# One decoder layer on eight cores: the prologue's order of work changed, its rotation moved to GpSimd, its shift products in fp32r, and two heads' maximum products in the two row halves of TensorE

## The chip, the cores and the metric

One Trainium2 chip, eight NeuronCores, one program on all eight; each core works on one sequence of the batch and they exchange nothing. The metric is the device time of the slowest core, in microseconds (us), as the median of several executions.

## The reference, cut to what matters

```python
x = x + self_attention(layernorm(x))             # 16 heads of 16, causal, 256 positions
x = x + cross_attention(layernorm(x), ctx)       # 16 heads, 1601 context rows of 64
x = x + ffn(layernorm(x))                        # 256 -> 1024 -> 256, quantised weights and activations

def cross_attention(h, kv_c):                    # latent form
    q_big   = (h @ Wq.T per head) @ w_kc_q[h]
    kv_rope = kv_c * cos + rotate_half(kv_c) * sin
    scores  = (q_big @ W_qr[h]) . (kv_rope @ W_kr[h])
    out     = softmax(scores) @ kv_rope @ w_kc_kv[h] @ Wo
```

## The kernel before, in words

Per core: 256 queries, 256 model columns, 16 heads. Since `q_r . k_r` is bilinear, the kernel folds the weights of each pair of heads first. `fold_b` multiplies `W_qr` with `w_kc_q`, `fold_c` the result with `W_kr`, `fold_m` that with `Wq`, `m_transposes` turns it: `M` takes a normalised row straight to the 64 context columns (`queries`). `fold_n` joins `w_kc_kv` with `Wo` into `N`.

The program has two parts. The **loop** runs over 52 score tiles (4 groups of 512 query columns by 13 tiles of keys). A tile's score products are L1186 (fp32r high halves) and L1187 (low halves with the row of shifts), and L1197 multiplies the exponentials with the values. Before a group's first score its row maxima must be known. They come from 32 **unit** products a group (L1165: 128 queries of one head by 402 keys), each read out of its PSUM bank by one VectorE `tensor_reduce` (L711), then `neg_max`, `shift_transposes` (L1172) and the copies `shift_rows` on ScalarE. The units of groups 1 to 3 run inside the loop; those of group 0 run ahead of it.

The **prologue** is all that stands ahead of the loop: layer norm, self-attention of query tiles 0 and 1, the folds, the rotation of the context (`rope_sin`, `rope_cos` on VectorE, L623 to L631, then a copy on GpSimd, L408), the transposed keys, group 0's queries and units. In the self-attention, `max_scores` (L963, L971) computes scores with queries on partitions, `head_max` (L643) takes maxima, `attention_shifts` (L1008) transposes them, `shift_transposed` copies them to `a_nmT`, `key_scores` (L982, L991) computes the scores again with keys on partitions, and `key_shifts` (L999) adds the shifts to them by a product of ones with `a_nmT`; `exps` (L468), `sums` (L1021), `att_v` (L1037), `att_out` (L1121) and `residual` (L696) follow.

The order is written out by hand for every engine; each engine works through its own queue strictly. The eight PSUM banks have an equally fixed order of users (`use`, `fill`): an item waits until the bank's user before it has been read out. `full[bank]` and `free[bank]` are the semaphores. SyncE issues all loads in one order: x tile 0, wk, wq, the mask of the queries, x tile 1, wv, context, sin, cos, W_qr and w_kc_q (first half), W_kr, wo, Wq (first half), then the second halves, w_kc_kv and Wo. TensorE starts with ten `keep_warm` products.

Group 0's unit uses 64 of the 128 rows of the array, one head after the other:

```python
rows = slice(0, P if g else DC)                  # DC = 64
pe.matmul(bank(*name)[:, 0:CH], QA[g % 2][rows, s, blk * P:(blk + 1) * P], K1[rows, ks:ks + CH], start=True, stop=True)
```

Of the kernel before, what the change touches and what calls it, by code (L numbers as in the profile page):

```python
# [23 lines left out]
F32 = mybir.dt.float32  # L24
# [7 lines left out]
P = 128  # L32
# [81 lines left out]
for _b, _x in ((7, ("x1T", 0)), (7, ("q", 0)), (6, ("k", 0)), (7, ("v", 0)),):  # L114
    use(_b, *_x)
fill(0, 0)
fill(1, 4)
for _b, _x in ((3, ("nmT", 0)), (2, ("K", 3)), (1, ("K", 1)), (0, ("K", 0)), (2, ("K", 2)), (1, ("B", 0)), (7, ("asum", 0)), (6, ("C", 0, 0)),
              (1, ("C", 0, 1)), (5, ("x1T", 1)), (4, ("att", 0)), (7, ("MT", 0)), (4, ("k", 1)), (7, ("B", 1)), (4, ("op", 0)), (5, ("q", 1)),):
    use(_b, *_x)  # L120
fill(3, 0)
for _b, _x in ((7, ("x2T", 0)), (4, ("C", 1, 0)), (5, ("C", 1, 1)), (7, ("MT", 1)), (5, ("MT", 3)),):
    use(_b, *_x)
fill(2, 0)
for _b, _x in ((5, ("M", 0)), (7, ("M", 1)), (4, ("MT", 2)), (7, ("qp", 0)), (4, ("nmT", 1)), (4, ("M", 2)),):
    use(_b, *_x)
fill(4, 0)
for _b, _x in ((4, ("u", 0, 4, 0, 0)), (5, ("u", 0, 4, 0, 1)), (6, ("u", 0, 4, 1, 0)), (4, ("u", 0, 4, 1, 1)), (7, ("u", 0, 5, 0, 0)),
# [26 lines left out]
ring_use("nm", 0)  # L155
# [26 lines left out]
def decoder(nc, a):  # L182

    with ExitStack() as ctx:
# [10 lines left out]
        ones = sb("ones", [P, P])  # L195
# [80 lines left out]
        names = ("qmask", "x0", "x1", "wk", "wq", "wv", "wo", "ctx", "cos", "sin", "kcq0", "kcq1", "wqr0", "wqr1", "wkr", "Wq0", "Wq1", "kckv", "Wo",  # L276
# [7 lines left out]
        rope_mul, rope_done, kv_dup = sem("rope_mul"), sem("rope_done"), sem("kv_dup")  # L284
# [42 lines left out]
        def _(sp):  # L327
# [12 lines left out]
            load("qmask", qmask[:, :], a["qmask"])  # L340
# [29 lines left out]
        def _(pool):  # L370
# [5 lines left out]
            pool.wait_ge(const, 5)  # L376
# [18 lines left out]

            rstd("a0")
            rstd("a1")
# [5 lines left out]
            pool.memset(vs[:, :, :, :], 0.0).then_inc(const2, 1)  # L403
            pool.wait_ge(const2, 5)
            pool.memset(K2[DC:DC + 1, :].bitcast(F32), 1.0).then_inc(const2, 1)
            pool.wait_ge(const2, 6)
            pool.wait_ge(rope_done, 1)
            pool.tensor_copy(kv[:, :, DC:2 * DC], kv[:, :, 0:DC]).then_inc(kv_dup, 1)  # L408
            rstd("b0")
            rstd("b1")  # L410
            def quantise(m, part, half):

                raw = ff_raw[m % 2][:, half * 1024:(half + 1) * 1024]
                if part == 0:
# [27 lines left out]
        def _(act):  # L442
# [104 lines left out]
            keys_high(3)  # L547
            keys_high(0)
            exps(1, 0)
            exps(1, 1)  # L550
            evac_use(Bs[:, 0:4, :], bank("B", 0).rearrange("p (l k) -> p l k", l=4), "B", 0)
            evac_use(CTs[:, 1, 0:4, :], bank("C", 0, 1)[:, 0:4 * DC].rearrange("p (l c) -> p l c", l=4), "C", 0, 1)
            evac_use(CTs[:, 0, 0:4, :], bank("C", 0, 0)[:, 0:4 * DC].rearrange("p (l c) -> p l c", l=4), "C", 0, 0)
            evac_use(*halves(x1T[:, :, own_cols(1)], "x1T", 1))
            evac_use(MT[:, 0:2, :], bank("MT", 0).rearrange("p (l d) -> p l d", l=2), "MT", 0)
            evac_use(*halves(kT[:, :, own_cols(1)], "k", 1))
            evac_use(*halves(x2T[:, :, own_cols(0)], "x2T", 0))
            evac_use(CTs[:, 0, 4:8, :], bank("C", 1, 0)[:, 0:4 * DC].rearrange("p (l c) -> p l c", l=4), "C", 1, 0)
            evac_use(M[:, 0, 0:512], bank("M", 0), "M", 0)
            evac_use(M[:, 1, 0:512], bank("M", 1), "M", 1)  # L560
            evac_use(MT[:, 4:6, :], bank("MT", 2).rearrange("p (l d) -> p l d", l=2), "MT", 2)
            query_high(0)
            query_copy(0)
            exps(4, 0)
            exps(4, 1)
            evac_use(M[:, 1, 512:1024], bank("M", 3), "M", 3)
            evac_use(N[:, 2:4, :], bank("N", 1).rearrange("p (l o) -> p l o", l=2), "N", 1)
            evac_use(N[:, 4:6, :], bank("N", 2).rearrange("p (l o) -> p l o", l=2), "N", 2)
            query_high(1)
            query_copy(1)  # L570
            exps(5, 0)
            exps(5, 1)
            evac_use(N[:, 6:8, :], bank("N", 3).rearrange("p (l o) -> p l o", l=2), "N", 3)
# [38 lines left out]
        def _(dve):  # L612
# [5 lines left out]
            def rope_sin():  # L618

                H = DC // 2  # L620
                dve.wait_ge(loaded["ctx"], 16)
                dve.wait_ge(loaded["sin"], 16)
                dve.tensor_tensor(kv[:, :, 0:H], kv_in[:, :, H:DC], sin[:, :, 0:H], ALU.mult)  # L623
                dve.tensor_tensor(kv[:, :, H:DC], kv_in[:, :, 0:H], sin[:, :, H:DC], ALU.mult).then_inc(rope_mul, 1)

            def rope_cos():
                dve.wait_ge(loaded["cos"], 16)
                dve.wait_ge(rope_mul, 1)
                dve.tensor_tensor(kv_in[:, :, :], kv_in[:, :, :], cos[:, :, :], ALU.mult).then_inc(rope_mul, 1)
                dve.wait_ge(rope_mul, 2)  # L630
                dve.tensor_tensor(kv[:, :, 0:DC], kv[:, :, 0:DC], kv_in[:, :, :], ALU.add).then_inc(rope_done, 1)  # L631

            def head_max(n, half):
                tt, part = min(n, 1), max(n - 2, 0)
                dve.wait_ge(f_full[n], half + 1)
                if tt and half == 0:
                    wait_full(dve, "nmT", 0)
                if tt == half == 0:
# [30 lines left out]
            def shift_transposed(tt):  # L669
                if tt:  # L670
                    dve.wait_ge(f_full[1], 2)
                evac_use(a_nmT, bank("nmT", tt), "nmT", tt)
# [7 lines left out]
            def q_out(tt):  # L680
                dve.wait_ge(loaded["qmask"], 16)
# [160 lines left out]

            dve.wait_ge(loaded["x0"], 16)
# [4 lines left out]
            q_out(0)  # L848
            norm_apply("a1", x_in[:, 1, :], xn[:, 1, :])
            evac_use(*halves(kT[:, :, own_cols(0)], "k", 0))  # L850
            rope_sin()
            values_out(0)
            rope_cos()
            head_max(0, 0)
            head_max(0, 1)
            shift_transposed(0)
            keys_high(1)
            key_low(3)
            key_low(1)
            key_low(0)  # L860
            keys_high(2)
            key_low(2)
            sums_inverse(0)
            attended(0)
            residual(0)
            freed(dve, "op", 0)
            norm_stats("b0", x1[:, 0, :])
            q_out(1)
            evac_use(Bs[:, 4:8, :], bank("B", 1).rearrange("p (l k) -> p l k", l=4), "B", 1)
            norm_apply("b0", x1[:, 0, :], xn2[:, 0, :])  # L870
            head_max(3, 0)
            evac_use(CTs[:, 1, 4:8, :], bank("C", 1, 1)[:, 0:4 * DC].rearrange("p (l c) -> p l c", l=4), "C", 1, 1)
            head_max(3, 1)
            evac_use(MT[:, 2:4, :], bank("MT", 1).rearrange("p (l d) -> p l d", l=2), "MT", 1)
            evac_use(MT[:, 6:8, :], bank("MT", 3).rearrange("p (l d) -> p l d", l=2), "MT", 3)
            head_max(2, 0)
            head_max(2, 1)
            shift_transposed(1)
            evac_use(M[:, 0, 512:1024], bank("M", 2), "M", 2)
            query_low(0)  # L880
            unit(0, 4, 0)
            unit(0, 4, 1)
            unit(0, 5, 0)
            unit(0, 5, 1)
            unit(0, 6, 0)
            unit(0, 6, 1)
            unit(0, 7, 0)
            unit(0, 7, 1)
            evac_use(N[:, 0:2, :], bank("N", 0).rearrange("p (l o) -> p l o", l=2), "N", 0)
            unit(0, 2, 0)  # L890
# [595 lines left out]
```

## Time and profile before

| | us |
|---|---|
| median of 3 runs (246.29 to 246.99) | 246.46 |
| the profiled execution: device time | 248.48 |
| its span on the slowest core (core 3) | 246.7 |
| the other cores' spans | 241.5 to 245.7 |
| core 3: first product of the loop (L1186) | 81.27 |

A span runs from a core's first instruction to its last. The device time of the profiled execution is 1.8 us above the slowest span. Times of a timeline are counted from the start of the span. `xN` counts instructions; one fp32 `matmul` of the program shows as two of them, one in fp32r or bf16 as one.

### The profile page before, as it was taken

The page shows a single profiled execution, that of the slowest core. Times are in us where ns is not written, and L with a number is a line of the kernel's source. Part 1 is how long each engine was busy: PE and PEld are TensorE (multiplying, and loading weights), DVE is VectorE, ACT ScalarE, POOL GpSimd, SP SyncE. Part 2 cuts the span into 40 slices and gives each one's busy share as a digit, 9 for nine tenths or more (in the row PEclk, how much of TensorE's full clock was granted, in tenths as well). Part 3 has the DMA queues.
Part 4 walks back from the last instruction along what each step waited for, and adds up shares of the span by engine and source line. Part 5 has one row for each costly group of instructions (what it writes and reads, how often), then busy time and mean ns, then how long its engine had stood idle before and what let it go on. Part 6 is the DMA issues. An engine that isn't in the chain of part 4 may idle for free.

```text
span 246.7 us, 3529 instructions; the slowest of 8 cores (241.5 to 246.7 us)
## 1 busy us (share of the span) xinstructions
PE 225.1 (91%) x1373; PEld 140.5 (57%) x1373; DVE 156.3 (63%) x272; ACT 100.9 (41%) x121; POOL 101.9 (41%) x77
## 2 busy tenths in 40 slices
PE   7747999998999899999899999899997899999983
PEld 6524775755756565555556646555645345446852
DVE  1366527588567788632497647897658169458764
ACT  2001511260162376438437448673353474630120
POOL 4420000000000105999939999707999921610100
PEclk9995999995899999999999999999999999999999
DMA  6999990000000800000001300000000000000000
GB/s 120 283 242 283 283 371 35 3 1 3 0 0 8 335 0 3 0 1 0 3 0 23 149 1 3 0 0 0 3 0 0 0 0 3 0 0 0 3 23 21
DMA packets 3792, 13.56 MB, mean 55 GB/s; under 512 B 576, under 2 KB 1088, under 8 KB 3008
## 3 DMA queue, kind: packets, MB, share of 16 engines
q1 hardware_dynamic: 3776, 13.34, 18.2%
q8 instruction: 11, 0.18, 0.4%
q14 instruction: 5, 0.04, 0.1%
HBM read 13.08 MB, written 0.26 MB: 54 GB/s over the span
## 4 chain that ended last, share of the span: by engine, by line
PE 80%; DVE 8%; DMA 5%; issue 3%; ACT 2%; SPq 1%; ACTq 0%; DVEq 0%
PE psum L1197 19%; PE psum L1165 12%; PE psum L1186 10%; PE psum L1187 9%; DMA rope_room<-in_cos 5%; PE psum L1142 3%; PE psum L1111 2%; PE psum L1231 2%; PE psum L999 2%; PE psum L1061 2%; PE psum L1088 2%; DVE vs L745 1%; SPq L329 1%; PE psum L1276 1%; PE psum L1037 1%
## 5 line engine op out<-in xcount | busy, mean ns | idle before, releaser
L427 POOL TENSOR_TENSOR fold_room<-fold_room 128x1024 f32<-128x1024 f32 (+1 forms) x33 | 78.3, 2373 | 41.0 <-DVE fold_room L734 32.3
L711 DVE TENSOR_REDUCE pmax<-psum 128x1 f32<-128x402 f32 x128 | 66.4, 570 | 22.0 <-PE psum L1165 22.0
L509 ACT ACTIVATE fold_room<-psum 128x1024 f32<-128x1024 f32 (+1 forms) x52 | 52.4, 1024 | 56.1 <-PE psum L1187 56.1
L1197 PE MATMUL psum<-fold_room,kv 128*64 128x512 f32 (+1 forms) x208 | 50.8, 605 | 1.4 <-ACT rope_room L444 1.4
L1186 PE MATMUL psum<-QA,K 128*128 128x512 f32 (+1 forms) x104 | 42.1, 405 | 1.5 <-DVE x L696 0.8
L1187 PE MATMUL psum<-QM,K 65*128 65x512 f32 (+1 forms) x104 | 41.1, 395 | 0.0
L1165 PE MATMUL psum<-K,QA 128*128 128x402 f32 (+1 forms) x128 | 36.4, 373 | 1.9 <-issue 1.0
L1165 PEld LDWEIGHTS psum<-K,QA 128*128 128x128 f32 (+1 forms) x128 | 22.3, 188 | 18.3 <-issue 10.3
L1186 PEld LDWEIGHTS psum<-QA,K 128*128 128x128 f32 (+1 forms) x104 | 19.3, 185 | 12.6 <-issue 7.7
L1197 PEld LDWEIGHTS psum<-fold_room,kv 128*64 128x64 f32 (+1 forms) x208 | 12.6, 136 | 24.1 <-issue 18.2
L388 POOL TENSOR_SCALAR ve_b<-mv_b 128x1 f32<-128x1 f32 x2 | 0.4, 221 | 62.1 <-DVE mv_b L616 62.1
L1187 PEld LDWEIGHTS psum<-QM,K 65*128 65x128 f32 (+1 forms) x104 | 19.3, 186 | 2.9
L745 DVE RECIPROCAL vs<-psum 128x256 f32<-128x256 f32 x6 | 10.5, 1754 | 6.8 <-PE psum L1206 6.8
L734 DVE TENSOR_TENSOR fold_room<-fold_room 128x1024 f32<-128x1024 f32 x9 | 11.0, 1221 | 3.0 <-POOL fold_room L427 2.6
L1276 PE MATMUL psum<-ones 128*128 128x128 f32 x70 | 10.2, 313 | 1.5 <-POOL ones L375 1.5
L1276 PEld LDWEIGHTS psum<-ones 128*128 128x128 f32 x70 | 10.0, 228 | 1.7 <-POOL ones L375 1.5
L701 DVE TENSOR_TENSOR QA<-psum,QA 64x512 fp32r<-64x512 f32 x8 | 5.5, 689 | 7.5 <-ACT QA L444 7.4
L1231 PE MATMUL psum<-N,qk_room 128*128 128x256 f32 x32 | 7.6, 385 | 1.7 <-DVE qk_room L750 1.7
L643 DVE TENSOR_REDUCE nmW<-psum 128x4 f32<-128x1024 f32 (+1 forms) x6 | 7.2, 1220 | 2.2 <-PE psum L971 2.2
L1142 PE MATMUL psum<-x2T,M 128*128 128x128 f32 x64 | 8.2, 278 | 0.0
L1142 PEld LDWEIGHTS psum<-x2T,M 128*128 128x128 f32 x64 | 7.7, 192 | 0.8 <-issue 0.6
L1231 PEld LDWEIGHTS psum<-N,qk_room 128*128 128x128 f32 x32 | 5.9, 190 | 3.7 <-DVE qk_room L750 2.1
(158 smaller groups left out, 256.2 us busy)
## 6 DMA issues: line engine op xcount, KB each, us to landing
fold_room<-in_Wq SPq DMA_DIRECT2D x2, 1024.0 KB, 19.1
WoT<-in_Wo SPq DMA_DIRECT2D x1, 2048.0 KB, 26.7
fold_room<-in_kc_q SPq DMA_DIRECT2D x4, 384.0 KB, 14.1
WoT<-in_w_gate SPq DMA_DIRECT2D x1, 1024.0 KB, 6.1
WoT<-in_w_up SPq DMA_DIRECT2D x1, 1024.0 KB, 8.2
WoT<-in_w_down SPq DMA_DIRECT2D x1, 1024.0 KB, 4.8
fold_room<-in_W_qr SPq DMA_DIRECT2D x4, 192.0 KB, 12.1
kckv<-in_kc_kv SPq DMA_DIRECT2D x1, 512.0 KB, 21.7
```

The costliest lines, as they stand in the source:

```text
L427: pool.tensor_tensor(acc[g % 2][0:m, :], acc[g % 2][0:m, :], probs[0:m, slot(t), :], ALU.add).then_inc(added[g], 1)
L509: act.activation(probs[0:m, slot(t), :].rearrange("p (s n) -> p s n", s=2), psum[0:m, 2 * (t % 2):2 * (t % 2) + 2, :], ACT.Exp).then_inc(p ...
L711: dve.tensor_reduce(pmax[:, s, blk, k:k + 1], bank(*name)[:, 0:CH], AX.X, ALU.max).then_inc(free[BANK[name]], 1)
L734: dve.tensor_tensor(acc[g % 2], acc[g % 2], probs[:, slot(t), :], ALU.add).then_inc(added[g], 1)
L745: dve.reciprocal(inv[:, cols], bank("sum", g)[:, cols]).then_inc((inv_done, free[BANK["sum", g]])[half], 1)
L1142: ins = pe.matmul(bank("qp", g)[:, l * P:(l + 1) * P], M[:, kt, hp * P:(hp + 1) * P], x2T[:, kt, tt * P:(tt + 1) * P], start=kt == 0, stop ...
L1165: pe.matmul(bank(*name)[:, 0:CH], QA[g % 2][rows, s, blk * P:(blk + 1) * P], K1[rows, ks:ks + CH], start=True, stop=True).then_inc(full[BA ...
L1186: pe.matmul(o, K1[:, k0:k0 + m], QA[g % 2][:, s, :], start=True, stop=False)
L1187: ins = pe.matmul(o, K2[:, k0:k0 + m], QM[g % 2][:, s, :], start=False, stop=True)
L1197: ins = pe.matmul(psum[s * DC:(s + 1) * DC, PV, :], kv[0:m, k, 0:DC], probs[0:m, slot(t), s * QC:(s + 1) * QC], start=k == 0, stop=k == NK ...
L1231: ins = pe.matmul(bank("out", tt)[:, 0:DM], ctxT[:, hp, tt * P:(tt + 1) * P], N[:, hp, :], start=hp == 0, stop=hp == NH // 2 - 1)
L1276: pe.matmul(psum[:, SC[0], 0:P], ones[:, :], ones[:, :], start=True, stop=True)
```

## The change

- TensorE's, VectorE's and ScalarE's orders in the prologue and the banks' users are written anew. Query tile 1 of the self-attention comes right after tile 0. The first half's folds and `queries(0)` come next, then group 0's units, between which the second half's folds, `values(1)`, `att_v(1)`, `fold_n` and `queries(1)` stand. All copies of banks are spread anew over VectorE and ScalarE.
- The rotation moves from VectorE's queue to GpSimd's, whole.
- `key_shifts` multiplies fp32r operands (`ones_r`, `a_nmT`, now a tile of its own) instead of fp32.
- `unit_both`: ScalarE also copies both heads' query block into `QU`, 128 partitions, and the two heads' unit products of group 0 read rows 0 to 63 and rows 64 to 127.
- The mask of the queries is no longer loaded, but computed on VectorE from the identity.
- The loop's code is the same; its bank ring starts one bank earlier.

```diff
@@ names, loads
-        names = ("qmask", "x0", "x1", ...
+        names = ("x0", "x1", ...
-            load("qmask", qmask[:, :], a["qmask"])
@@ tiles
-        a_nmT, a_inv = wd[...].bitcast(F32)[:, 0:QC], wu[:, 0, :].bitcast(F32)[:, 0:DM]
+        a_nmT, a_inv = sb("a_nmT", [P, QC], F32R), wu[:, 0, :].bitcast(F32)[:, 0:DM]
+        QU = a_nmT
@@ GpSimd
+            pool.memset(ones_r[:, :].bitcast(F32), 1.0).then_inc(const, 1)
...
             rstd("a0")
-            rstd("a1")
             (memsets of nmW, own, vs)
+            rstd("a1")
             (memset of K2's last row)
+            rope_sin()
+            rope_cos()
+            rope_sum()
             pool.wait_ge(rope_done, 1)
             pool.tensor_copy(kv[:, :, DC:2 * DC], kv[:, :, 0:DC]).then_inc(kv_dup, 1)
             rstd("b0")
             rstd("b1")
@@ ScalarE, query_high
+                if g == 0:
+                    act.wait_ge(f_full[5], 2)
+                    evac(QU[:, :], bank("qp", 0)).then_inc(both_high, 1)
@@ ScalarE, order (new)
+            x1T0, values_out(0), exps(1), B0, shift_transposed(1), C01, exps(5), keys_high(0), exps(4, 0), M1, keys_high(1),
+            exps(4, 1), query_high(0), query_copy(0), B1, values_out(1), C10, C11, MT3, MT2, M3, M2, N2, N1, N3,
+            query_high(1), query_copy(1), shift_rows(0)
@@ VectorE, order (new)
+            query_masks(), norm_stats a0, norm_apply a0, norm_stats a1, q_out(0), kT0, norm_apply a1, head_max(0, *), x1T1,
+            shift_transposed(0), q_out(1), kT1, head_max(2, *), head_max(3, 0), sums_inverse(0), attended(0), head_max(3, 1),
+            residual(0), norm_stats b0, C00, norm_apply b0, keys_high(3), key_low(3), MT1, key_low(0), MT0, x2T0, M0,
+            keys_high(2), key_low(1), key_low(2), query_low(0), sums_inverse(1), 10 units, attended(1), 22 units, neg_max(0),
+            query_low(1), N0, residual(1), norm_stats b1
@@ TensorE
-                    ins = pe.matmul(psum[:, FILL[n] + j, :], ones[rows, :], a_nmT[rows, :], start=False, stop=True, ...)
+                    ins = pe.matmul(psum[:, FILL[n] + j, :], ones_r[rows, :], a_nmT[rows, :], start=False, stop=True, ...)
+            def unit_both(u, c):
+                blk, cp = divmod(u, 2)
+                ks = CH_AT[2 * cp + c]
+                for s in range(2):
+                    wait_free(pe, "u", 0, u, c, s)
+                for s in range(2):
+                    name, rows = ("u", 0, u, c, s), slice(s * DC, (s + 1) * DC)
+                    pe.matmul(bank(*name)[:, 0:CH], QU[rows, blk * P:(blk + 1) * P], K1[rows, ks:ks + CH],
+                              start=True, stop=True).then_inc(full[BANK[name]], 1)
@@ TensorE, order (new)
+            x1_transposes(0), q0, k0, values(0), max_scores(0, 0), key_scores(0, 0), x1_transposes(1), attention_shifts(0), q1, k1,
+            key_shifts(0, 0), max_scores(1, 0), max_scores(1, 1), sums(0), att_v(0), fold_b(0), att_out(0), attention_shifts(1),
+            fold_c(0), key_scores(1, 1), key_shifts(1, 1), keys_transposed(3), keys_transposed(0), fold_m(1), fold_m(0),
+            key_scores(1, 0), key_shifts(1, 0), x2_transposes(0), m_transposes(1), m_transposes(0), keys_transposed(1),
+            keys_transposed(2), queries(0), sums(1), units_ready(0), both 61, both 00, both 41, fold_b(1), both 40, values(1),
+            fold_c(1), both 70, att_v(1), both 30, both 31, fold_m(3), both 51, both 71, fold_m(2), both 01, both 21,
+            m_transposes(3), m_transposes(2), both 20, both 50, fold_n(2), fold_n(1), both 10, both 60, fold_n(3), both 11,
+            queries(1), fold_n(0), shift_transposes(0), att_out(1)
```

The five lists are the new call sequences in short form; `both 61` is `unit_both(6, 1)`.

## Rows read from the trace of the kernel before

**Rows 1.** The page: busy time by engine, and the granted clock in 40 slices.
```profile
PE 225.1 (91%) x1373; PEld 140.5 (57%) x1373; DVE 156.3 (63%) x272; ACT 100.9 (41%) x121; POOL 101.9 (41%) x77
PEclk9995999995899999999999999999999999999999
```
**Rows 2.** One line's view, L1186, on cores 0 and 3: first and last start.
```profile
L1186 PEld LDWEIGHTS psum<-QA,K x104: 134/190/193, 76.1 to 212.9; 128*128 128x128 f32 x96, 128*65 128x65 f32 x8
...
L1186 PEld LDWEIGHTS psum<-QA,K x104: 134/189/193, 81.2 to 218.0; 128*128 128x128 f32 x96, 128*65 128x65 f32 x8
```
**Rows 3.** The chain that ended last: start, us, what.
```profile
4.45 11.13 DMA rope_room<-in_cos
15.61 1.04 DVE rope_room L629
...
17.61 2.36 DVE nmW L643 x2
20.11 1.09 PE psum L1008 x4
```
**Rows 4.** Timeline of TensorE: start, us, engine, line, count, [idle before, releaser].
```profile
10.69 1.03 PE L963 MATMUL psum<-masks,identb 128*128 128x512 bf16 x4
...
14.81 0.39 PE L982 MATMUL psum<-identb,masks 128*128 128x512 bf16 x1 [1.24 <-DVE vs L667]
...
20.11 1.09 PE L1008 MATMUL psum<-ident,nmW 128*128 128x128 f32 x4 [3.83 <-DVE nmW L643]
...
22.94 2.09 PE L999 MATMUL psum<-wd,ones 32*128 32x512 f32 x8
...
52.80 4.05 PE L1165 MATMUL psum<-K,QA 64*128 64x402 f32 x13
...
58.78 5.08 PE L1111 MATMUL psum<-WoT,kckv 128*64 128x256 f32 x24 [0.88 <-ACT M L444]
63.80 2.04 PE L1165 MATMUL psum<-K,QA 64*128 64x402 f32 x8
...
69.58 1.04 PE L999 MATMUL psum<-wd,ones 32*128 32x512 f32 x8
...
76.54 1.08 PE L1111 MATMUL psum<-WoT,kckv 128*64 128x256 f32 x8
...
78.57 0.66 PE L1172 MATMUL psum<-ident,nmW 128*128 128x128 f32 x4
```
**Rows 5.** Stages of 1 us on core 3: the column PEclk is the granted clock.
```profile
18.00:19.00 1.00, 0.00 (x0) 0.00 (x0) 1.00 (x2) 0.00 (x0) 0.72 (x1) 1.00 1.01 264
19.00:20.00 1.00, 0.00 (x0) 0.00 (x0) 0.96 (x1) 0.00 (x0) 0.00 (x0) 0.53 1.02 348
...
25.00:26.00 1.00, 1.00 (x10) 0.70 (x6) 0.00 (x0) 0.94 (x2) 0.00 (x0) 0.56 1.02 203
...
56.00:57.00 1.00, 1.00 (x5) 0.52 (x4) 1.00 (x4) 0.00 (x0) 0.00 (x0) 0.80 0.00 0
...
63.00:64.00 1.00, 1.00 (x7) 0.48 (x4) 0.00 (x0) 0.20 (x2) 0.00 (x0) 0.79 0.00 0
```
**Rows 6.** Timelines of VectorE and of TensorE's weight loads, the same columns.
```profile
52.15 7.83 DVE L711 TENSOR_REDUCE pmax<-psum 128x1 f32<-128x402 f32 x16
...
75.80 1.76 DVE L648 RECIPROCAL wu<-psum 128x256 f32<-128x256 f32 x1 [0.21 <-PE psum L1021]
...
50.97 0.48 PEld L1165 LDWEIGHTS psum<-K,QA 64*128 64x128 f32 x3 [0.33 <-issue]
```
**Rows 7.** Costliest groups, GpSimd's additions; GpSimd's copy in its timeline.
```profile
L427 POOL TENSOR_TENSOR fold_room<-fold_room 128x1024 f32<-128x1024 f32 (+1 forms) x33 | 78.3, 2373 | 41.0 <-DVE fold_room L734 32.3
...
17.84 0.88 POOL L408 COPY kv<-kv 128x832 f32<-128x832 f32 x1 [4.72 <-DVE kv L631]
```
**Rows 8.** DMA issues: KB each, median us from issue to landing; one issue's start.
```profile
fold_room<-in_Wq SPq DMA_DIRECT2D x2, 1024.0 KB, 19.1
...
9.71 0.57 SPq L329 DMA_DIRECT2D fold_room<-in_Wq  x1
```

More of the change, by code:

```diff
@@ L556, in _ @@
[L556 to L559, printed above, removed]
+            exps(5, 0)
+            exps(5, 1)
+            keys_high(0)
+            exps(4, 0)
             evac_use(M[:, 1, 0:512], bank("M", 1), "M", 1)
-            evac_use(MT[:, 4:6, :], bank("MT", 2).rearrange("p (l d) -> p l d", l=2), "MT", 2)
+            keys_high(1)
@@ L635, in head_max @@
                 dve.wait_ge(f_full[n], half + 1)
-                if tt and half == 0:
+                if tt:
                     wait_full(dve, "nmT", 0)
-                if tt == half == 0:
+                else:
                     dve.wait_ge(const2, 1)
@@ L848, in _ @@
             q_out(0)
+            evac_use(*halves(kT[:, :, own_cols(0)], "k", 0))
             norm_apply("a1", x_in[:, 1, :], xn[:, 1, :])
[L850 to L853, printed above, removed]
             head_max(0, 0)
             head_max(0, 1)
+            evac_use(*halves(x1T[:, :, own_cols(1)], "x1T", 1))
             shift_transposed(0)
[L857 to L862, printed above, removed]
+            q_out(1)
+            evac_use(*halves(kT[:, :, own_cols(1)], "k", 1))
+            head_max(2, 0)
+            head_max(2, 1)
+            head_max(3, 0)
             sums_inverse(0)
             attended(0)
+            head_max(3, 1)
             residual(0)
@@ L874, in _ @@
+            key_low(3)
             evac_use(MT[:, 2:4, :], bank("MT", 1).rearrange("p (l d) -> p l d", l=2), "MT", 1)
[L875 to L879, printed above, removed]
-            query_low(0)
[L881 to L884, printed above, removed]
@@ L901, in _ @@
-            unit(0, 1, 1, (1,))
-            neg_max(0)
-            attended(1)
+            key_low(0)
+            evac_use(MT[:, 0:2, :], bank("MT", 0).rearrange("p (l d) -> p l d", l=2), "MT", 0)
+            evac_use(*halves(x2T[:, :, own_cols(0)], "x2T", 0))
+            evac_use(M[:, 0, 0:512], bank("M", 0), "M", 0)
+            keys_high(2)
+            key_low(1)
+            key_low(2)
+            query_low(0)
+            sums_inverse(1)
+            unit(0, 0, 0, (1,))
+            unit(0, 6, 1, (1,))
@@ new lines, in _ @@
+            unit(0, 0, 0, (0,))
+            unit(0, 4, 0, (0,))
+            unit(0, 4, 0, (1,))
+            unit(0, 4, 1, (1,))
+            unit(0, 7, 0, (1,))
+            unit(0, 4, 1, (0,))
+            unit(0, 6, 1, (0,))
+            unit(0, 7, 0, (0,))
+            attended(1)
+            unit(0, 3, 0, (1,))
+            unit(0, 3, 1, (1,))
+            unit(0, 3, 1, (0,))
+            unit(0, 7, 1, (0,))
+            unit(0, 7, 1, (1,))
+            unit(0, 5, 1, (0,))
+            unit(0, 0, 1, (0,))
@@ new lines, in _ @@
+            unit(0, 2, 1, (1,))
+            unit(0, 0, 1, (1,))
+            unit(0, 2, 0, (1,))
+            unit(0, 5, 0, (1,))
+            unit(0, 5, 1, (1,))
+            unit(0, 5, 0, (0,))
+            unit(0, 2, 1, (0,))
+            unit(0, 3, 0, (0,))
+            unit(0, 1, 0, (0,))
+            unit(0, 6, 0, (1,))
+            unit(0, 6, 0, (0,))
+            unit(0, 1, 1, (1,))
+            unit(0, 1, 1, (0,))
+            unit(0, 1, 0, (1,))
+            unit(0, 2, 0, (0,))
+            neg_max(0)
@@ L1312, in _ @@
             key_scores(0, 0)
+            x1_transposes(1)
             attention_shifts(0)
-            keys_transposed(3)
-            keys_transposed(1)
-            keys_transposed(0)
+            project_in("q", wq, 1)
+            project_in("k", wk, 1)
             key_shifts(0, 0)
-            keys_transposed(2)
-            fold_b(0, (0, 1))
-            fold_b(0, (2, 3))
+            max_scores(1, 0)
+            max_scores(1, 1)
             sums(0)
+            att_v(0)
+            fold_b(0)
@@ L1322, in _ @@
+            att_out(0)
+            attention_shifts(1)
             fold_c(0)
-            x1_transposes(1)
-            att_v(0)
-            fold_m(0)
-            project_in("k", wk, 1)
-            fold_b(1, (0, 1))
-            att_out(0)
-            project_in("q", wq, 1)
-            fold_b(1, (2, 3))
-            max_scores(1, 1)
-            x2_transposes(0)
-            fold_c(1)
-            fold_m(1)
-            fold_m(3)
-            max_scores(1, 0)
-            m_transposes(0)
@@ L1338, in _ @@
-            m_transposes(1)
-            fold_m(2)
-            queries(0, (0, 1))
-            attention_shifts(1)
-            queries(0, (2, 3))
-            m_transposes(2)
-            key_scores(1, 0)
-            units_ready(0)
-            unit(0, 4, 0)
-            unit(0, 4, 1, (0,))
-            key_shifts(1, 0)
-            unit(0, 4, 1, (1,))
-            unit(0, 5, 0)
-            unit(0, 5, 1)
-            unit(0, 6, 0)
-            unit(0, 6, 1)
-            unit(0, 7, 0)
-            unit(0, 7, 1)
@@ L1356, in _ @@
-            m_transposes(3)
-            fold_n(0)
-            fold_n(1)
-            fold_n(2)
-            unit(0, 2, 0)
-            unit(0, 2, 1)
-            unit(0, 3, 0)
-            unit(0, 3, 1)
-            queries(1, (0, 1))
-            queries(1, (2, 3))
             key_scores(1, 1)
             key_shifts(1, 1)
-            values(1)
-            unit(0, 0, 0)
-            unit(0, 0, 1)
-            unit(0, 1, 0)
-            unit(0, 1, 1)
-            sums(1)
-            att_v(1, (0,))
+            keys_transposed(3)
@@ new lines, in _ @@
+            keys_transposed(0)
+            fold_m(1)
+            fold_m(0)
+            key_scores(1, 0)
+            key_shifts(1, 0)
+            x2_transposes(0)
+            m_transposes(1)
+            m_transposes(0)
+            keys_transposed(1)
+            keys_transposed(2)
+            queries(0)
+            sums(1)
+            units_ready(0)
+            unit_both(6, 1)
+            unit_both(0, 0)
+            unit_both(4, 1)
+            fold_b(1)
+            unit_both(4, 0)
@@ new lines, in _ @@
+            values(1)
+            fold_c(1)
+            unit_both(7, 0)
+            att_v(1)
+            unit_both(3, 0)
+            unit_both(3, 1)
+            fold_m(3)
+            unit_both(5, 1)
+            unit_both(7, 1)
+            fold_m(2)
+            unit_both(0, 1)
+            unit_both(2, 1)
+            m_transposes(3)
+            m_transposes(2)
+            unit_both(2, 0)
+            unit_both(5, 0)
+            fold_n(2)
+            fold_n(1)
+            unit_both(1, 0)
@@ L1375, in _ @@
+            unit_both(6, 0)
             fold_n(3)
-            att_v(1, (1,))
+            unit_both(1, 1)
+            queries(1)
+            fold_n(0)
             shift_transposes(0)
```

135 lines of the change are left out of this document (64 added, 71 removed), and 13 rows, old and new, of the table FILL.

## The prediction, on record before the result

> **What bounds the kernel now.** I read the page first. TensorE is busy 91% of the span, VectorE 63%, ScalarE and GpSimd 41% each [rows 1]. So TensorE's own work and its waits set the end, and the granted clock matters: it stands at half speed in slice 3, and partly in slices 9 and 10. Then where the loop begins: 76.1 us on core 0, 81.2 on core 3 [rows 2]. The spans are 241.5 and 246.7, so from there both cores need 165.4 and 165.5 us. The loop is the same everywhere, the cores differ in the prologue alone, and the prologue is what the change touches. The loop's code stays, and its ring of banks only turns by one. I count 165.4 us for it after the change too, and ask only when its first score product starts.
>
> The chain of waits tells what sets the prologue's beginning [rows 3]. The cosine table lands at 15.6 us; VectorE multiplies, adds, then does `head_max(0)` at 17.6, and TensorE, which waited 3.83 us, transposes the shifts at 20.1. The maxima's scores had been ready much earlier: the eight masks and products of `max_scores(0, 0)` end at about 12.75 (start 10.69 plus two pieces of about 1 us [rows 4]). VectorE's strict queue kept them waiting behind the rotation. From 20.1 us to 79.3 the chain stays on TensorE but for one piece. In the timeline of TensorE the reader is to see three kinds of loss behind that: idle time, half clock, and pacing by VectorE.
>
> **The sum, on core 3's prologue (81.27 us).**
>
> 1. *Idle removed.* 3.83 us (above); 1.24 us before a mask product that waits for a bank which `values_out(0)` frees, and that copy stood behind `rope_sin` on VectorE; 0.88 us ahead of `fold_n(0)`, which waited for `M` [rows 4]. The new order has the copy on ScalarE, which is idle there, the rotation on GpSimd, and a unit between `M`'s copies and `fold_n`. Together 5.95 us.
> 2. *Half clock removed.* After TensorE stood idle the clock is at 0.53 in 19 to 20 and still 0.56 in 25 to 26 [rows 5]; TensorE works from 20.1, so 5.8 us run at half rate and 2.9 are lost. After the units that VectorE paced it falls in 56 to 57 and is back in 63 to 64 [rows 5]; less the idle 0.88 that is 5.6 us, 2.8 lost. Both causes go: the idle time, and the long run of units alone (now at most two `unit_both` stand together between folds, after the first three). 5.7 us.
> 3. *Pacing removed.* 13 units took 4.05 us, where 8 units with free banks took 2.04 [rows 4], 0.255 each: 3.3. So 0.75 us.
> 4. *Shift products.* `key_shifts` takes 1.04 us at full clock (2.09 at half) [rows 4], three times. In fp32r its eight instructions become four. Below: a quarter of 1.04, 0.26, if the four row groups still overlap. Above: 0.97, what four 512-column bf16 masks take, which don't overlap [rows 4]. The same place in the array as before speaks for the lower end; I take 0.35. 3 x 0.69 = 2.1 us.
> 5. *Units.* 32 at 0.255 are 8.2 us. A pair in two row halves costs, below, one unit's stream, 0.17 (its two halves wholly beside each other; a third less than the 0.255), above 0.51 (nothing overlaps). `key_shifts` shows four row groups overlapping: four fp32 products of 512 columns in 1.04 us, where one alone would need nearly that [rows 4]. I take 0.35 with the switch between modes in it: 16 x 0.35 = 5.6. So 2.6 us.
>
> Sum: 5.95 + 5.7 + 0.75 + 2.1 + 2.6 = 17.1 us.
>
> *What comes new.* I walked through the new queues with the old durations. `head_max(0)` runs from 12.8 to 15.15, under `key_scores(0, 0)`; then TensorE waits some 0.4 for the copy of x1T1 and 0.4 for k1; from 20.5 to 27.5 VectorE (three `head_max`, 1.76 for the reciprocal [rows 6], `attended`) and TensorE have about 7 us each. The first unit starts near 41.8 us. Between it and `neg_max` TensorE has about fifteen pieces of 1.03 us (two each for `fold_b`, `att_v`, `fold_m`, `queries`, four `fold_n`, one each for `values`, `fold_c`, the transposes; [rows 4] has 1.08 for a `fold_n`) and 5.6 us of units: 21.0. VectorE has 32 reductions at 0.49 (7.83 for 16 [rows 6]), 1.76, 0.42 and two `query_low`, 19.3. The two are nearly equal, so banks will be waited for, about 1.5 us in my walk. With the two waits above and the handovers between engines I book 2.7 us in all against the 17.1: **14.4 us**.
>
> *Check from the walk:* 41.8 + 21.0 + 1.5 = 64.3, the shifts' transposes; the way from there to the first score is today 81.27 - 78.57 = 2.7 us [rows 4], and its parts (transposes, copies of the shift rows, `att_out(1)`, `residual(1)`) stay. 67.0, and the sum says 66.9.
>
> *Costed at nothing.* The rotation on GpSimd: its adds of 1024 columns take 2373 ns, so 832 cost at most 1.93, its copy 0.88 [rows 7]; two halves, product, sum, copy: 6.7 us from the landing of sine (13.3), end at about 20.4. What needs it is `keys_transposed(3)` at about 31, and `rstd("b0")`, now queued behind it, at 28.6: eight us of cover. `rstd("a1")`, now behind memsets of 2 us, needs x1 at 8.4 anyway, and these end before 7. The mask computed on VectorE (two small operations) lies before x0 lands at 3; one more memset delays the warm-up by 0.14 us, hidden by the wait for wv at 9.7. The copy to `QU` adds 0.6 us on ScalarE, beside `sums(1)`. Loads: one small one fewer, the rest in the same order. The nearest is the first half of Wq: issued at 9.71, landed in about 19 [rows 8], 29 at the latest; wanted at about 32. wg and wu still wait for the last copy of `N`, now right before the loop, and are wanted 7 us into it.
>
> The profiled execution took 248.48 us and 81.27 becomes 66.9, 234.1; the median stands 2.0 below it, so **232.0 us**.
>
> **A rule that speaks against it.** Ahead of a group of units TensorE's weight load shows 0.33 us of idle time put down to issue [rows 6]. The Trainium skill ("TensorEngine Tiling (Array Packing)", Key Properties) says that a change of tiling mode drains the engine; that gap agrees with it, what it costs no row isolates. The new order has ten groups of units among folds with other shapes, the old one four, so 12 more switches.
>
> **Rivals.**
> - *Each switch costs what that row shows, on top:* 12 x 0.33 = 4.0 us, 236.0. For it: the gap stands at nearly every change of shape. Against it: it is a gap of the loads, while products still run, and TensorE's groups follow each other at full pace. 0.10.
> - *The halves don't overlap:* 16 x (0.51 - 0.35) = 2.6 us, 234.6. Against it: the four row groups of `key_shifts`. 0.08.
> - *The clock still falls once on the slowest core*, in the opening (little TensorE work before 10 us) or among the units, which fill only half the array: 6.5 us at half rate, 3 us lost, 235. For it: cores 0 and 3 differ by such falls. 0.15.
> - *No new waits:* the whole 17.1, about 229.3. 0.08.
> - *Slower: GpSimd's rotation is late.* If it were, `keys_transposed` and, through `rstd("b0")`, the first group's queries would stand. It has to come over 8 us late to be seen at all and some 23 late to eat the 14.4: its five operations would need about four times their 6.7 us. Nothing on the page speaks for it; then 247 to 250. 0.02.
> - The change does nothing, because the waits for weights take the place of the removed ones: the same margin argument on Wq, which would need to land 17 us later. 0.01.
>
> My forecast, 230.5 to 234, has the remaining 0.56. The range takes in the no-wait case's side and the three small losses: 228.5 to 236.5. 0.3% is about what a measurement of this kernel can tell from no change. Faster 0.97, same 0.01, slower 0.02.
>
> **What would show it.** First L1186 at about 67 us on core 3 and about 165.4 us from there to the end on each core; no idle of over 1 us on TensorE between 10 us and the loop; clock 1.00 in all stages after 10 us (else the clock rival); key shifts as four instructions in about 0.35 us; pairs of unit products at 0.35 us or less, their starts well under 0.17 apart; rotation done on GpSimd by 21 us; the first unit at about 42. I am wrong where a VectorE copy that I took for timely stands behind a long reduction, and TensorE idles on a bank long enough for its clock to fall.

## The result, and the profile after

The changed kernel is faster: the ratio to the kernel before is 0.9424, 95% interval 0.9387 to 0.9460. The profiled execution took 232.88 us and the median is 232.93; 232.0 was forecast for the median. (Executions in which two or more cores stood at a lower mean granted clock, mostly 0.87 to 0.88, and ran some 16 us behind are left out everywhere: here three of five, 248.6 to 249.5 us.)

The page of the kernel after, against [rows 1]: busy time by engine, the granted clock.

```profile
PE 215.5 (93%) x1361; PEld 136.6 (59%) x1361; DVE 152.5 (66%) x269; ACT 102.5 (44%) x123; POOL 108.0 (47%) x82
PEclk9999999999999999999999999999999999999999
```

TensorE is busy 9.6 us less and no slice shows a lower clock. The other 6.1 of the 15.7 us by which the slowest span shrank (246.7 to 231.0) were idle time.

The loop's first score product, L1235 (L1186 before), on cores 0 and 5 of the kernel after, against [rows 2].

```profile
L1235 PEld LDWEIGHTS psum<-QA,K x104: 134/190/193, 63.5 to 200.3; 128*128 128x128 f32 x96, 128*65 128x65 f32 x8
...
L1235 PEld LDWEIGHTS psum<-QA,K x104: 134/189/193, 65.6 to 202.4; 128*128 128x128 f32 x96, 128*65 128x65 f32 x8
```

Core 5 has the longest span: 231.0 - 65.6 = 165.4 us, the loop's time before. About 67 was forecast for its start. The other cores begin the loop at 63.0 to 63.6; the median over the eight is 63.3, and was 78.25 (76.1 to 81.2).

The timeline of TensorE on core 5 of the kernel after, against [rows 4].

```profile
7.32 2.05 PE L1344 MATMUL psum<-qk_room,wq 128*128 128x128 f32 x8 [0.57 <-ACT qk_room L466]
...
16.59 0.63 PE L1047 MATMUL psum<-ident,nmW 128*128 128x128 f32 x4
...
18.98 0.51 PE L1038 MATMUL psum<-a_nmT,ones_r 32*128 32x512 f32 x4
19.42 1.04 PE L1002 MATMUL psum<-masks,identb 128*128 128x512 bf16 x4
...
42.10 0.82 PE L1202 MATMUL psum<-K,a_nmT 64*128 64x402 f32 x6
42.99 1.97 PE L1100 MATMUL psum<-fold_room 96*64 96x128 f32 x32
45.20 0.45 PE L1202 MATMUL psum<-K,a_nmT 64*128 64x402 f32 x2 [0.25 <-DVE pmax L737]
...
62.90 0.66 PE L1221 MATMUL psum<-ident,nmW 128*128 128x128 f32 x4
...
65.64 0.47 PE L1235 MATMUL psum<-QA,K 128*128 128x512 f32 x1 [1.22 <-ACT QM L466]
```

`attention_shifts` (L1047) now stands at 16.6 us with no wait ahead of it. The first three pairs of units take 0.89 us to the next start, 0.30 a pair. In the last row TensorE idles 1.22 us ahead of the loop (0.82 us before, on every core) for the shift rows, which stand in ScalarE's queue behind `query_copy(1)`. The first row is the surprise: eight products in 2.05 us. On core 1 of the same execution, in its timeline, they take 1.16:

```profile
6.74 1.16 PE L1344 MATMUL psum<-qk_room,wq 128*128 128x128 f32 x8 [0.64 <-DMA wq<-in_wq]
```

Core 5 is at half rate until about 10.9 us, and that is why it begins the loop 2 us after the rest.

The rotation in the timeline of GpSimd, core 5, against [rows 7]:

```profile
11.87 1.06 POOL L401 TENSOR_TENSOR kv<-rope_room 128x416 f32<-128x416 f32 x1 [1.55 <-DMA rope_room<-in_sin]
12.89 1.06 POOL L402 TENSOR_TENSOR kv<-rope_room 128x416 f32<-128x416 f32 x1
14.09 1.94 POOL L407 TENSOR_TENSOR rope_room<-rope_room 128x832 f32<-128x832 f32 x1
16.11 1.94 POOL L411 TENSOR_TENSOR kv<-kv,rope_room 128x832 f32<-128x832 f32 x1
18.12 0.88 POOL L429 COPY kv<-kv 128x832 f32<-128x832 f32 x1
```

Five operations, 6.88 us, done at 19.0; `keys_transposed(3)` wants the result at 32.3.

### The profile page after: what moved, and what is told of

It reads as the page before. It is cut to its first block, busy times and chain, and to the rows that moved or that the text cites. A ratio compares the mean times of both kernels' runs of the same rounds, so it can differ in the third digit from the quotient of the medians.

```text
span 231.0 us, 3524 instructions; the slowest of 8 cores (228.5 to 231.0 us)
## 1 busy us (share of the span) xinstructions
PE 215.5 (93%) x1361; PEld 136.6 (59%) x1361; DVE 152.5 (66%) x269; ACT 102.5 (44%) x123; POOL 108.0 (47%) x82
## 4 chain that ended last, share of the span: by engine, by line
PE 82%; DVE 11%; ACT 4%; issue 2%; POOL 0%; DVEq 0%; POOLq 0%
PE psum L1246 20%; PE psum L1235 10%; PE psum L1236 9%; PE psum L1214 9%; PE psum L1325 3%; DVE vs L771 3%; PE psum L1181 2%; PE psum L1344 2%; DVE qk_room L776 2%; PE psum L1280 2%; PE psum L1202 2%; PE psum L1127 2%; PE psum L1010 1%; PE psum L1030 1%; PE psum L1150 1%
## 5 line engine op out<-in xcount | busy, mean ns | idle before, releaser
L1235 PE MATMUL psum<-QA,K 128*128 128x512 f32 (+1 forms) x104 | 42.1, 405 | 1.9 <-ACT QM L466 1.5
L1214 PE MATMUL psum<-K,QA 128*128 128x402 f32 x96 | 27.3, 364 | 1.7 <-DVE QA L727 1.0
L1235 PEld LDWEIGHTS psum<-QA,K 128*128 128x128 f32 (+1 forms) x104 | 19.3, 185 | 13.0 <-issue 6.5
L1214 PEld LDWEIGHTS psum<-K,QA 128*128 128x128 f32 x96 | 17.2, 189 | 13.6 <-issue 8.1
L498 ACT ACTIVATE sa_room<-psum 128x1024 f32<-128x1024 f32 x6 | 5.9, 1022 | 10.2 <-PE psum L1038 10.2
```

What stands on the lines that cost most here:

```text
L1214: pe.matmul(bank(*name)[:, 0:CH], QA[g % 2][:, s, blk * P:(blk + 1) * P], K1[:, ks:ks + CH], start=True, stop=True).then_inc(full[BANK[nam ...
L1235: pe.matmul(o, K1[:, k0:k0 + m], QA[g % 2][:, s, :], start=True, stop=False)
```

## The experiments

Twelve runs follow: the changed kernel once more, and eleven variants of it or of the kernel before. *Start* is the median over the eight cores of the loop's first score product in the profiled execution; the ratio is to the kernel before on the same chip.

| kernel | start, us | ratio (95% interval) |
|---|---|---|
| before | 78.25 | 1 |
| changed | 63.3 | 0.9424 (0.9387 to 0.9460) |
| changed, again (after_again) | 63.55 | 0.9426 (0.9388 to 0.9465) |
| changed, fp32 shifts (a_shift32) | 65.5 | 0.9534 (0.9496 to 0.9573) |
| changed, units in one half (a_one_half) | 65.1 | 0.9496 (0.9430 to 0.9561) |
| changed, rotation on VectorE (a_rope_dve) | 68.0 | none; one execution, 238.07 us |
| changed, all three undone (a_order_only) | 72.75 | 0.9774 (0.9735 to 0.9814) |
| before, rotation on GpSimd (b_rope_pool) | 79.35 | 1.0023 (0.9995 to 1.0050) |
| before, fp32r shifts (b_shift_r) | 77.5 | 1.0051 (1.0024 to 1.0078) |
| before, units in two halves (b_halves) | 78.1 | 0.9986 (0.9968 to 1.0004) |
| before, all three (b_all_parts) | 78.85 | 1.0006 (0.9980 to 1.0032) |
| changed, shift rows first (c_tail) | 63.1 | 0.9401 (0.9371 to 0.9432) |
| changed, longer warm-up (c_warm) | 63.55 | 0.9387 (0.9344 to 0.9430) |
| changed, both (c_both) | see text | none |

**One part undone in the changed kernel.**

a_shift32:

```diff
-pe.matmul(psum[:, FILL[n] + j, :], ones_r[rows, :], a_nmT[rows, :], ...)
+pe.matmul(psum[:, FILL[n] + j, :], ones[rows, :], a_nmT[rows, :], ...)      # a_nmT in fp32; QU a tile of its own
```

> The changed kernel with its shift products in fp32 again. My sum: they lie on TensorE's path in a part where TensorE is the bound. They show now at 0.44 to 0.53 us from start to next start, and at 1.04 in the kernel before, so 1.6 us more in all: about 234.5. Rival: VectorE or ScalarE sets the pace there and the products hide: under 0.5 us more.

2.2 us at the median start. The shift products' rows, core 1 of the changed kernel and core 1 of a_shift32, timeline of TensorE:

```profile
16.55 0.51 PE L1038 MATMUL psum<-a_nmT,ones_r 32*128 32x512 f32 x4
29.38 0.59 PE L1038 MATMUL psum<-a_nmT,ones_r 32*128 32x512 f32 x4
```
```profile
17.11 1.14 PE L1038 MATMUL psum<-wd,ones 32*128 32x512 f32 x8
30.75 1.04 PE L1038 MATMUL psum<-wd,ones 32*128 32x512 f32 x8
```

From start to next start the three take 1.07, 0.97 and 0.97 us against 0.45, 0.52 and 0.52, so 1.5 us, as expected; most of the rest is the opening, which came later in this execution (first query product at 7.3 us on the typical core, 6.9 in the changed kernel). The rival, that other engines pace this part, falls. In device time the run took 236.45 us, more than the 234.5 expected: in its profile the two slowest cores, 3 and 6, both opened at half rate and lost 1.6 us inside the loop, which the edit does not touch.

a_one_half:

```diff
-name, rows = ("u", 0, u, c, s), slice(s * DC, (s + 1) * DC)
-pe.matmul(bank(*name)[:, 0:CH], QU[rows, blk * P:(blk + 1) * P], K1[rows, ks:ks + CH], ...)
+name, rows = ("u", 0, u, c, s), slice(0, DC)
+pe.matmul(bank(*name)[:, 0:CH], QA[0][rows, s, blk * P:(blk + 1) * P], K1[rows, ks:ks + CH], ...)
```

> The changed kernel with both heads' unit products of group 0 in rows 0 to 63, one after the other, and no copy to QU. My sum: 32 units at 0.255 instead of 5.56 us for the sixteen pairs, 2.6 us more: 235.5. Rival: VectorE's reductions pace this stretch anyway (19.3 us of work against 21.0), so most of it hides and under 1 us shows. A third way: the longer run of units lets the clock fall, 5 us more.

Timeline of TensorE, core 4 of a_one_half: the first unit group and the last row of the stretch.

```profile
39.89 1.36 PE L1201 MATMUL psum<-K,QA 64*128 64x402 f32 x6
41.19 1.97 PE L1099 MATMUL psum<-fold_room 96*64 96x128 f32 x32
...
62.37 0.66 PE L1220 MATMUL psum<-ident,nmW 128*128 128x128 f32 x4
```

The same on core 1 of the changed kernel:

```profile
39.67 0.82 PE L1202 MATMUL psum<-K,a_nmT 64*128 64x402 f32 x6
40.56 1.97 PE L1100 MATMUL psum<-fold_room 96*64 96x128 f32 x32
...
60.47 0.66 PE L1221 MATMUL psum<-ident,nmW 128*128 128x128 f32 x4
```

Three pairs: 1.30 us to the next start against 0.89. The stretch from the first unit to the shifts' transposes: 22.5 against 20.8, so the halves are worth 1.7 us. By the starts of their neighbours the units save 2.2 (7.8 to 5.6), and 0.5 comes back as the two short waits of the changed kernel (0.25 for VectorE, 0.22 put to issue), which are absent here. Neither 2.6 nor under 1; the clock didn't fall ahead of the loop on any core. The device time, 236.12 us against 235.5 expected, again has a fall inside the loop in it (four cores of the profile need 166.9 to 167.0 us for it instead of 165.4).

a_rope_dve:

```diff
 # VectorE
 norm_apply("a1", x_in[:, 1, :], xn[:, 1, :])
+rope_sin()
+rope_cos()
+rope_sum()
 head_max(0, 0)
```

> The changed kernel with the rotation back in VectorE's queue ahead of head_max(0). My theory: head_max(0) again waits for the cosine table and the rotation, TensorE idles 2 to 4 us before attention_shifts(0) and its clock falls for some 6 us: 5 us more, about 238. Rival: without the fall of the clock, 2 us, 235. Rival: the new order has enough other work for TensorE, under 0.5.

Timelines of TensorE in a_rope_dve, core 2 and then core 3:

```profile
16.59 0.53 PE L1335 MATMUL psum<-ident,xn 128*128 128x128 f32 x2 [2.42 <-DVE nmW L666]
17.72 1.09 PE L1047 MATMUL psum<-ident,nmW 128*128 128x128 f32 x4 [0.60 <-DVE nmW L666]
```
```profile
16.80 0.41 PE L1335 MATMUL psum<-ident,xn 128*128 128x128 f32 x2 [0.60 <-DVE nmW L666]
17.93 0.63 PE L1047 MATMUL psum<-ident,nmW 128*128 128x128 f32 x4 [0.72 <-DVE nmW L666]
```

Core 3 opened slowly, so TensorE had less to wait; its clock didn't fall, and it began the loop at 66.8, the first of the eight. Core 2 idled 3 us, its clock was at 0.5 in 18 to 20, and it began at 67.9, like the typical core. So the rotation in VectorE's queue costs 4.7 us here at the median start, of idle time and the fall behind it. The theory's 5 us held; in device time one execution alone speaks for it.

a_order_only has all three edits undone.

> The changed kernel with all three undone: rotation on VectorE, fp32 shifts, units in one half. If the parts add up, 1.6 + 2.6 + 5 more than the changed kernel: about 242, so the new order by itself would be worth 4 to 5 of the 14 us. If they overlap (one wait hides the other), 238 to 240. Rival: the order alone carries nearly the whole gain, 235.

Start 72.75: 9.45 us later than the changed kernel, where the three single steps add up to 2.2 + 1.8 + 4.7 = 8.7. In this order they add, to within 0.8 us. The new order by itself (with the copies spread anew and the mask computed, which no run takes apart) takes 78.25 to 72.75, 5.5 us.

**One part alone in the kernel before.** The edits are the change's own, in the old queues.

```diff
 # b_rope_pool: rope_sin/rope_cos leave VectorE's queue; GpSimd, ahead of the copy that made kv_dup:
+rope_sin()
+rope_cos()
+rope_sum()
 # b_shift_r: ones_r and a_nmT in fp32r;  b_halves: QU, and
-rows = slice(0, P if g else DC)
+rows = slice(0, P) if g else slice(s * DC, (s + 1) * DC)
```

> The kernel before with the rotation on GpSimd alone. The sum as I wrote it would give the idle 3.83 and 1.24 us and the half clock, up to 8 us. But in the old order the transposes of the keys come right after the shifts, and GpSimd, about twice as slow, has them ready only at 19 to 20.5 us: TensorE would wait there instead and its clock still fall. So I expect 1 to 2 us less, about 245; the part pays only with the new order. Rival: 238 to 240.

> The kernel before with fp32r shifts alone. Of the three, one runs at half clock (2.09 us) and two at full (1.04); at 0.5 us each, and about 0.9 at half clock, 2.2 us less: 244.3. Rival: the next wait takes it (ScalarE's exps), 246.0 or more.

> The kernel before with the two heads' units in two row halves alone. Sixteen of its 32 units run one after another with VectorE's reductions at 0.49 us each behind them, so the products' time hides; the two runs of eight with free banks would go from 2.04 to 1.2 us. So 0 to 1.6 us less, I take 1.0: 245.5. Rival: the full 2.6 us, 243.9. Rival: TensorE waits more between units and its clock falls earlier: slower, 247.

The starts moved by +1.1, -0.75 and -0.15 us. The timeline of TensorE in b_rope_pool, core 3, tells the first:

```profile
14.86 0.63 PE L1011 MATMUL psum<-ident,nmW 128*128 128x128 f32 x4 [0.49 <-DVE nmW L648]
18.50 2.08 PE L1051 MATMUL psum<-ident,kv 65*128 65x65 f32 x9 [3.01 <-POOL kv L428]
20.50 2.09 PE L1002 MATMUL psum<-wd,ones 32*128 32x512 f32 x8
```

The shifts are transposed at 14.9 us, and TensorE then waits 3.01 us for the rotated keys, which the old order wants next and GpSimd has later than VectorE had. The clock falls as before. The wait has changed its name, not its length.

For b_shift_r, core 3, the timeline of TensorE at the second of the three shift products:

```profile
48.61 0.51 PE L1000 MATMUL psum<-a_nmT,ones_r 32*128 32x512 f32 x4
49.67 4.40 PE L1166 MATMUL psum<-K,QA 64*128 64x402 f32 x13 [0.55 <-DVE pmax L712]
```

The product takes 0.51 us, and TensorE then waits 0.55 us for VectorE's maxima. From its start to the first of the 13 units 1.06 us pass, on all eight cores; in the kernel before it was 1.07, on all eight too, with the fp32 product in place of the wait (on core 3 from 51.73 us, where L999 starts, to the 52.80 of [rows 4]). This saving is given back at once.

On some cores a second wait takes more: core 5 of the kernel before, core 3 of b_shift_r, the timeline of TensorE at `fold_b(1)`.

```profile
30.26 1.09 PE L1061 MATMUL psum<-fold_room 96*64 96x128 f32 x16 [2.39 <-issue]
```
```profile
30.27 1.09 PE L1062 MATMUL psum<-fold_room 96*64 96x128 f32 x16 [2.50 <-issue]
```

Both resume at 30.3 us. What `fold_b(1)` waits for there are its bank, free by then, and the loads of W_qr's and w_kc_q's second halves; that it is these loads I conclude, the view says only issue. On cores that come early, what was saved ahead of 30 us is given back there: cores 5 and 7 of the kernel before and core 3 of b_shift_r wait so, the others come later and don't (core 3 of the kernel before came at 33.4). In device time b_shift_r is even 0.5% slower: the slowest core of its profile is one whose clock fell for longer (page's clock 0.957, the typical core of that run 0.979) and once more inside the loop. Why that falls more often here stays open.

For b_halves: the 13 units that VectorE paced (4.05 us in [rows 4]) take 3.92 on core 1, the eight after them 2.04 as before.

```profile
49.26 3.92 PE L1170 MATMUL psum<-K,QU 64*128 64x402 f32 x13
60.13 2.04 PE L1170 MATMUL psum<-K,QU 64*128 64x402 f32 x8
```

The eight don't get shorter although the halves differ, since their banks are not free. The timeline of the weight loads of the same eight, core 1 of b_halves:

```profile
60.13 0.30 PEld L1170 LDWEIGHTS psum<-K,QU 64*128 64x128 f32 x4 [0.39 <-issue]
60.89 0.18 PEld L1170 LDWEIGHTS psum<-K,QU 64*128 64x128 f32 x1 [0.46 <-ACT N L446]
61.24 0.19 PEld L1170 LDWEIGHTS psum<-K,QU 64*128 64x128 f32 x2 [0.17 <-DVE pmax L715]
61.73 0.18 PEld L1170 LDWEIGHTS psum<-K,QU 64*128 64x128 f32 x1 [0.30 <-DVE pmax L715]
```

The first four come together; the fifth waits for ScalarE's copy of `N`, and the rest wait for VectorE's maxima. All eight cores show these three waits. So the readers of the banks set the pace in this run of units too.

b_all_parts puts the three together.

> The kernel before with all three parts (rotation on GpSimd, fp32r shifts, row halves) in the old order; some small tiles share memory to make room. One by one the parts gave +1.1, -0.7 and -0.1 us at the start of the loop (median core). Theory: in the old order their sum stays near zero, 245 to 247, since the wait for the second-half weights near 30 us and VectorE's pace take what they give. Rival: together they free each other, 240.

1.0006. The three parts are worth nothing in the old order; in the new one they are worth 9.45 us at the start of the loop.

**What was left.**

c_tail and c_warm:

```diff
 query_high(1)
-query_copy(1)
 shift_rows(0)
+query_copy(1)
```
```diff
-WARM_UP = 10
+WARM_UP = 12
+pool.memset(ones[:, :], 1.0).then_inc(const, 1)      # first of GpSimd's queue
...
-pe.wait_ge(const, 6)
+pe.wait_ge(const, 1)
 keep_warm(WARM_UP)
```

> The changed kernel with ScalarE's query_copy(1) moved behind shift_rows(0). TensorE idles 1.22 us ahead of the loop for the shift rows, which stand behind that 1.06 us copy. Theory: the first score comes 0.8 us earlier (then att_out(1) binds), 232.1. Rival: what the copy delays later (group 1 needs it only at tile 13) or VectorE's residual(1) takes it back: 232.9.

> The changed kernel with the memset of ones first in GpSimd's queue, the warm-up waiting for it alone, and 12 warm-up products instead of 10. It starts 0.7 us earlier. Theory: the slowest core is one that opens at half rate to 11 us; with more work ahead of x1_transposes every core is at full rate by 7 us: 2 us less, 231. Rival: the two more products delay x1_transposes and nothing is won: 233.

c_tail: 232.15 us (232.07 to 232.33) against 232.82 (232.74 to 232.83) of the changed kernel beside it, 0.7 us. The wait ahead of the loop is 0.67 us, 0.55 shorter; core 3:

```profile
62.63 0.47 PE L1235 MATMUL psum<-QA,K 128*128 128x512 f32 x1 [0.67 <-ACT QM L466]
```

c_warm: no core of its profile opens at half rate (1.13 to 1.16 us for the eight query products on all eight), and all begin the loop at 62.7 to 63.8. Yet its times run from 230.75 to 232.81, median 232.34. In the profile core 0, start 63.8, has a span of 230.9, 167.1 us of loop instead of 165.4. Its stages of 2 us inside the loop (the column PEclk as in [rows 5]):

```profile
174.00:176.00 2.00, 2.00 (x7) 0.68 (x8) 1.04 (x3) 0.00 (x0) 1.91 (x2) 0.57 0.00 0
176.00:178.00 2.00, 2.00 (x6) 0.52 (x3) 0.00 (x0) 0.00 (x0) 1.74 (x5) 0.58 0.00 0
```

Of its six executions two had no such core and took 230.75 and 230.92 us; in the other four a core at a mean granted clock of 0.990 to 0.993 was the slowest, 1.7 to 2.2 us behind the typical one. So the theory was right on the opening and held for the time in two executions of six.

c_both:

> Both edits on the changed kernel: the shift rows ahead of the copy, and the earlier, longer warm-up. The first left 232.15, the second between 230.75 and 232.81 (in its profile no core opened cold any more; one core was slower by a fall of the clock inside the loop). If they add, 230.2 to 232.2, median about 231.6. Rival: a fall of the clock in the loop on one of eight cores is there in nearly every execution, and the median stays at 232.1.

One of its eight executions counts, 232.05 us, so there is no ratio. Its profile is of another one; in it cores 0 to 3 have spans of 227.9 to 230.2 and starts of 62.5 to 63.2. But core 7, at a mean granted clock of 0.991 hardly slowed, began the loop at 65.1. Its first query products, in the timeline of TensorE:

```profile
7.69 1.90 PE L1344 MATMUL psum<-qk_room,wq 128*128 128x128 f32 x8 [1.02 <-DMA wq<-in_wq]
```

They run near half rate again, after a wait for the weights. So the longer warm-up did not keep every core from a slow opening. Whether both edits together beat c_tail is open; c_tail has the lowest median shown.

## Why the prediction was right, point by point

- *The loop is 165.4 us and stays so.* Held.
- *Idle removed, 5.95 us.* On core 3, the one I read, the three waits are gone, and with them a fourth of 1.08 us that I had taken to stay (as the wait for wv at 9.7; the row puts it down to VectorE's copy):

```profile
9.75 1.10 PE L1303 MATMUL psum<-wv,qk_room 128*128 128x256 f32 x4 [1.08 <-DVE qk_room L686]
```

  a_rope_dve gives 4.7 us for the rotation with the clock's fall, where my terms had 3.83 and 2.9. What I missed, having read only the slowest core, is a wait at `fold_b(1)` on cores 5 and 7 (2.39 and 2.28 us), which the new order removes too.
- *Half clock removed, 5.7 us.* No recorded fall is left in the prologue on any core. But half of the rival that I gave 0.15, a slow opening of one core, is there: core 5 lost 2 us, in the second run (after_again) two cores did. It costs the slowest core 2 us in each profile of the changed kernel. That the long run of units *causes* the second fall is argued, not shown: seven cores of the kernel before fell behind it, core 0 ran the same units and did not.
- *Shift products, 2.1 us.* Mis-sized: 0.44 to 0.53 us each instead of 0.35, so 1.5 to 1.6 us. Four of 512 columns in that time still overlap, since four masks need 0.97.
- *Units, 2.6 us.* The pairs take 5.56 us by their neighbours' starts, 5.6 forecast. The 32 single units were booked too high: 0.255 each came from eight units that I took to have free banks. But their weight loads waited twice for VectorE's maxima (0.18 and 0.19 us on core 3); the rows of a_one_half have 0.22 to 0.23 each and 7.8 us in all, not 8.2. Undone, the halves give back 2.2 of work and 1.7 of time.
- *New waits, 2.7 us.* From the first unit to the loop core 5 shows 0.25, 0.23 and 1.22 us. The last was today's 0.82 in my walk and grew, since `queries(1)` now ends just before; I had let `query_copy(1)` pass as unchanged. New are therefore 0.25, 0.23 and 0.40 us, 0.9 in all; the waits of 0.4 for the copy of x1T1 and for k1 did not come. This term was three times too high.
- *GpSimd 6.7 us, done by 20.4.* 6.88, done at 19.0. First unit near 41.8: 42.1 on core 5, 39.7 on core 1.
- *Drain at each switch, 4 us.* Not seen at that size: a lone pair takes 0.36 to 0.38 us to the next start where banks are free, three pairs 0.89, so a visit costs some 0.1 us beside its pairs (an estimate from these two), where the rival had 0.66 for its two switches. The Trainium skill ("TensorEngine Tiling (Array Packing)", Key Properties) says that a change of tiling mode drains the engine. These rows neither confirm that nor speak against it.

On core 3 itself the sum was too small: its loop starts at 63.6, 17.6 us earlier and not 14.4. The stretch ahead of the loop on core 3, before and after (the columns as in [rows 5]):

```profile
0.00:81.27 81.27, 70.99 (x640) 48.54 (x640) 48.27 (x82) 21.33 (x33) 8.03 (x25) 0.92 0.46 128
0.00:63.60 63.60, 59.34 (x627) 42.69 (x627) 44.74 (x80) 22.92 (x35) 14.15 (x30) 1.00 0.55 161
```

TensorE's busy time fell by 11.65 us, where terms 2 to 5 said 11.15. Its idle time fell by 6.0, where 5.95 - 2.7 said 3.25; the missing 2.8 are the fourth wait (1.08) and the new waits booked too high (1.8). That the forecast of 66.9 lies near the slowest core's 65.6 is in part luck: a cold opening of another core, which I had put aside, took back 2 of these 3 us. The last step had luck too. The profiled execution was to take 234.1 and took 232.88; the 2.0 us by which the median of the kernel before stands below its profile have no counterpart after the change, where profile and median agree.

What the sum did not say is that its terms are no separate gains: taken alone in the old order the same edits give nothing in device time (1.0023, 1.0051, 0.9986).

## What to carry to other kernels

A part's worth belongs to the order it stands in. Moving work to a slower engine, or making a product cheaper, paid only once something else stood next in TensorE's queue; so ask of each saving what the bound engine does next and whether that is ready. Read more than the slowest core: waits for loads show on the early ones. And where the time is that of the slowest of eight, a fault that hits one core at random costs as much as one that hits all: the cold opening of one core, 2 us, and the fall inside the loop on one core, 1.6 us.

## What the runs showed of the hardware

- The granted clock on the page and in the stages stood at full in the opening of core 5 of the changed kernel, while the same products took 2.05 instead of 1.13 us, half rate. Take the first microseconds' clock from durations.
- In the kernel before TensorE idled 3.0 to 3.8 us ahead of L1008 on every core. On six the granted clock then fell to 0.5; on cores 5 (3.10 us) and 7 (3.12 us) it stayed at full, though core 4 fell with 3.01. Core 7 fell later, after two more waits of 0.68 and 2.28 us. After the paced run of units it fell on seven cores and not on core 0. With waits of 0.60 and 0.72 us (core 3 of a_rope_dve) it did not fall. So the length of one wait does not tell alone whether the clock falls. Core 5, its timeline of TensorE and the stage behind the wait:

```profile
17.23 0.63 PE L1008 MATMUL psum<-ident,nmW 128*128 128x128 f32 x4 [3.10 <-DVE nmW L643]
...
18.00:19.00 1.00, 1.00 (x12) 0.83 (x14) 1.00 (x2) 0.35 (x2) 0.00 (x0) 1.00 1.08 363
```

- Two 64-row products in different row halves with 402 columns run at 0.30 us a pair, 0.43 when both are in the same half (0.89 and 1.30 us for three pairs), where no bank is waited for.
- Four 32-row fp32r products of 512 columns, one in each row group, take 0.44 to 0.53 us to the next start; in fp32, as eight instructions, 0.97 to 1.07.
